# Six layers of windowed attention: query groups of all four batches packed into full units of 128 rows, ticks in quarters, PSUM banks dealt out anew

### What does this kernel compute?

```python
DEPTH, HEADS, DIM_HEAD, WINDOW, QK_SCALE = 6, 16, 64, 32, 8.0
def attn_layer(x, Wqkv, qs, ksc, Wo):        # x is shift_tokens(x): half of the features one token late
    q, k, v = split(x @ Wqkv)                # 3 x 1024 columns
    q, k = l2norm(q) * qs, l2norm(k) * ksc
    q = q * cos * scale + rotate_half(q) * sin * scale
    k = k * cos / scale + rotate_half(k) * sin / scale
    # local_attention: a query i sees the keys i-32 .. i
    sim = where(mask, -max, einsum('bhwie,bhwje->bhwij', q, look(k)) * QK_SCALE)
    out = einsum('bhwij,bhwje->bhwie', softmax(sim), look(v))
    return out @ Wo
for l in range(DEPTH):
    x = attn_layer(shift_tokens(x), ...) + x
    x = ffn_layer(x, ...) + x                # layer norm, x@W1, a * gelu(gate), @W2
```

### Which lines change?

The groups of all four batches of a layer are numbered through and packed four to a unit, so that each layer has 14, 13, 12, 11, 10, 9 query units (69) and one more key unit each (75), all full. A unit can hold groups of two batches; its queries' inputs are then copied side by side by GpSimd (`join`), its masks and rotary tables come as patterns by unit, and the result is added in pieces. Keys lie in a ring of four units; a group whose 64 keys wrap around the ring takes two matmuls per head instead of one. A tick is four slots of one projected part each, and every engine has a fixed place in the slots for each stage; the output projection falls in the tick after. Scores and outputs share the two S banks, products get four A banks; the rotated parts have a ring of five instead of four and are turned with a lag of four instead of three; norms are taken for two parts at once; the softmax scaling is done in two halves. The next layer's wqkv is loaded during attention instead of during the MLP, and the mask comes as bf16 from the host.

```diff
@@ -2728,79 +2729,92 @@
 def groups_of(n_q, window):
 
     n_groups = -(-n_q // G)
...
+    return n_groups, n_groups + window // G
+
+
+def patterns(n_groups):
+
+    return n_groups // math.gcd(n_groups, PER_UNIT)
...
+def packed_attention(chip, tag, t, heads, window, n_q, sems, first_mask, loads):
 
 
     nc = chip.nc
     PAIRS, INNER = heads // 2, heads * HD
     PARTS, GH, HALF_PAIRS = INNER // CH, CH // HD, heads // 4
     KEYS = G + window
...
+    NQ, NK = groups_of(n_q, window)
+    Q_PATTERNS, K_PATTERNS = patterns(NQ), patterns(NK)
+    NU, LAG, AHEAD, VRING, TRING, KRING, QRING = NQ, 4, 2, 2, 5, 4, TOK // P // PAIRS
+    CUT = NK * G
+    used = slice(WIN - CUT, WIN)
+
+    def groups_in(n):
+        return [(s, s // NQ, s % NQ) for s in range(n * PER_UNIT, (n + 1) * PER_UNIT)]
+
+    def pieces(n):
+        out = []
+        for b in range(BATCH):
+            here = [(s, i) for s, of, i in groups_in(n) if of == b]
+            if here:
+                out.append((b, WIN - (NQ - here[0][1]) * G, len(here) * G, (here[0][0] - n * PER_UNIT) * G))
+        return out
+
+    split_units = [n for n in range(NU) if len(pieces(n)) > 1]
+    key_of = lambda s: s + s // NQ
+    groups, last_group = [], []
     for n in range(NU):
-        for of_k, cuts, us in ((True, k_units, keys_of(n)), (False, q_units, [n % UPB])):
-            for u in us:
-                groups += [(n // UPB, of_k, *cuts[u], 0 if u == 0 else u + 4 - len(cuts), part, n) for part in range(PARTS)]
-        value_units.append([n // UPB * KPB + u for u in keys_of(n)])
+        for u in ((0, 1) if n == 0 else (n + 1,)):
+            groups += [(True, u, part) for part in range(PARTS)]
+        groups += [(False, n, part) for part in range(PARTS)]
         last_group.append(len(groups))
...
+    NG, FIRST = len(groups), last_group[0]
+    slots_at = lambda n: list(range(FIRST)) if n == -AHEAD else list(range(FIRST + PER_UNIT * (n + AHEAD - 1), FIRST + PER_UNIT * (n + AHEAD)))
+    ticks = range(-AHEAD, NU + AHEAD)
+    exists = lambda n: 0 <= n < NU
+    values_at = lambda n: n + AHEAD if n + AHEAD <= NU else None
 
     through_A, through_T = [], []
...
+    for n in ticks:
+        for k, g in enumerate(slots_at(n)):
+            through_A += [("g", g)] * (g < NG)
+            through_T += [("g", g - LAG)] * (0 <= g - LAG < NG)
+            if k == 0:
+                through_A += [("o", n - 2)] * exists(n - 2)
+            if k == 1:
+                through_T += [("p", n - 1, i) for i in range(2) if exists(n - 1)]
+            if k in (2, 3) and values_at(n) is not None:
+                through_A += [("v", values_at(n), k - 2)]
+            if k == 3:
+                through_T += [("o", n - 1, i) for i in range(2) if exists(n - 1)]
     place_A = {item: k for k, item in enumerate(through_A)}
     place_T = {item: k for k, item in enumerate(through_T)}
...
-        kT = sbuf(ctx, nc, f"{tag}_kT", [P, 2, PAIRS, WIN - k_first])
-        qT = chip.x[:, :].rearrange("p (s h q) -> p s h q", s=TOK // P // PAIRS, h=PAIRS)
-        QRING = TOK // P // PAIRS
+        kT = sbuf(ctx, nc, f"{tag}_kT", [P, PAIRS, KRING * P])
+        qT = chip.x[:, :].rearrange("p (s h q) -> p s h q", s=QRING, h=PAIRS)
         vn = sbuf(ctx, nc, f"{tag}_vn", [P, 2, INNER])
         vs = sbuf(ctx, nc, f"{tag}_vs", [P, VRING, PER_UNIT, PAIRS, HD])
-        t1, t2, sq = [sbuf(ctx, nc, f"{tag}_{n}", [P, ring, GH, 2, HD // 2]) for n, ring in (("t1", GRING), ("t2", 2), ("sq", 2))]
-        ssq, rn = [sbuf(ctx, nc, f"{tag}_{n}", [P, GRING, GH]) for n in ("ssq", "rn")]
+        t1, t2, sq = [sbuf(ctx, nc, f"{tag}_{n}", [P, ring, GH, 2, HD // 2]) for n, ring in (("t1", TRING), ("t2", 2), ("sq", 2))]
+        ssq, rn = [sbuf(ctx, nc, f"{tag}_{n}", [P, 2, 2, GH]) for n in ("ssq", "rn")]
         p = sbuf(ctx, nc, f"{tag}_p", [P, 2, PAIRS, 2, KEYS])
         nmx = sbuf(ctx, nc, f"{tag}_nmx", [P, 2, 2, PAIRS])
         tot, rec = [sbuf(ctx, nc, f"{tag}_{n}", [P, 2, PAIRS, 2]) for n in ("tot", "rec")]
         pT = sbuf(ctx, nc, f"{tag}_pT", [P, 2, PAIRS, P])
         o = sbuf(ctx, nc, f"{tag}_o", [P, PAIRS, 2, HD])
         oT = sbuf(ctx, nc, f"{tag}_oT", [P, PAIRS, P])
-        A, T, S, O = [[psum(ctx, nc, f"{tag}_{n}{i}", [P, CH]) for i in range(2)] for n in "ATSO"]
-        (hb_in, late_in, h_high_in, h_low_in, proj_ps, sq_in, t1_in, t2_in, ssq_in, ln_in, rn_in, cap_in, sum_in, final_in, turn_ps, turned,
+        A = [psum(ctx, nc, f"{tag}_A{i}", [P, CH]) for i in range(4)]
+        T, S = [[psum(ctx, nc, f"{tag}_{n}{i}", [P, CH]) for i in range(2)] for n in "TS"]
+        (hb_in, late_in, h_high_in, h_low_in, joined_in, proj_ps, sq_in, t1_in, t2_in, ssq_in, ln_in, rn_in, cap_in, sum_in, final_in, turn_ps, turned,
          v_ps, v_in, v_saved, v_spread, s_ps, max_in, less_in, exp_in, tot_in, rec_in, norm_in, pt_ps, pt_in, av_ps, o_in, ot_ps, ot_in, wo_ps,
          x_in) = sems
         h_high, h_low, w_high, w_low, wo = (t[n] for n in ("h_high", "h_low", "w_high", "w_low", "wo"))
-        hb, mask, tabs, seen, vd = t["hb"], t["mask16"], t["tabs"], t["seen"], t["vd"]
-        by_head = lambda bank, n: bank[0:rows(n), :].rearrange("p (h k) -> p h k", h=PAIRS)
-        by_pair = lambda bank, n: bank[:, :].rearrange("p (h q) -> p h q", h=HALF_PAIRS)[:, :, 0:n]
+        x_high, x_low = t["x_high"], t["x_low"]
+        hb, tabs, seen, vd = t["hb"], t["tabs"], t["seen"], t["vd"]
+        mask = t["mask"][:, :, :].bitcast(BF16)
+        by_head = lambda bank: bank[:, :].rearrange("p (h k) -> p h k", h=PAIRS)
+        by_pair = lambda bank: bank[:, :].rearrange("p (h q) -> p h q", h=HALF_PAIRS)
         block = ctx.enter_context(nc.Block())
 
...
             def free_A(item):
-                k = place_A[item] - 2
+                k = place_A[item] - len(A)
                 if k < 0:
                     return
                 kind, i = through_A[k][0], through_A[k][1]
@@ -2853,68 +2863,80 @@
                 if kind == "o":
                     pe.wait_ge(ot_in, 2 * i + through_T[k][2] + 1)
 
-            def product(out, b, start, columns):
-                tokens = slice(start, start + P)
-                for i, (h, w) in enumerate(((h_high, w_high), (h_low, w_high), (h_high, w_low))):
-                    mm = nc.tensor.matmul(out, h[:, b, tokens], w[:, columns], start=i == 0, stop=i == 2)
+            def product(out, high, low, columns):
+                for i, (h, w) in enumerate(((high, w_high), (low, w_high), (high, w_low))):
+                    mm = nc.tensor.matmul(out, h, w[:, columns], start=i == 0, stop=i == 2)
                 return mm
 
             def project(g):
-                b, of_k, start, _, _, part, _ = groups[g]
+                of_k, u, part = groups[g]
                 first = INNER * of_k + part * CH
-                pe.wait_ge(h_low_in, b + 1)
+                if of_k:
+                    pe.wait_ge(h_low_in, (PER_UNIT * u + PER_UNIT - 1) // NK + 1)
+                    high, low = h_high[:, u * P:(u + 1) * P], h_low[:, u * P:(u + 1) * P]
+                elif u in split_units:
+                    k = split_units.index(u)
+                    pe.wait_ge(joined_in, 4 * (k + 1))
+                    high, low = x_high[:, k, :], x_low[:, k, :]
+                else:
+                    pe.wait_ge(h_low_in, PER_UNIT * u // NQ + 1)
+                    at = (key_of(PER_UNIT * u) + 1) * G
+                    high, low = h_high[:, at:at + P], h_low[:, at:at + P]
                 free_A(("g", g))
-                product(A[place_A["g", g] % 2][:, :], b, start, slice(first, first + CH)).then_inc(proj_ps, 1)
+                product(A[place_A["g", g] % len(A)][:, :], high, low, slice(first, first + CH)).then_inc(proj_ps, 1)
...
             def scores(n):
-                b, start, ng = unit(n)
-                j = first_mask if n % UPB == 0 else n % UPB + 3 - UPB
                 pe.wait_ge(turned, last_group[n])
                 need(pe, less_in, 2 * n)
-                m = mask[:, j, :].unsqueeze(1).broadcast_to([P, PAIRS, KEYS])
+                need(pe, o_in, 2 * (n - 1))
+                m = mask[:, first_mask + n % Q_PATTERNS, :].unsqueeze(1).broadcast_to([P, PAIRS, KEYS])
                 for r in range(2):
-                    nc.tensor.matmul(by_head(S[r], n), t["ident16"][:, 0:rows(n)], m, start=True, stop=False)
+                    nc.tensor.matmul(by_head(S[r]), t["ident16"][:, :], m, start=True, stop=False)
                 for h in range(PAIRS):
-                    for g in range(ng):
-                        k0 = start + g * G - window - k_first
+                    for g, (s, _, _) in enumerate(groups_in(n)):
+                        k0 = key_of(s) % (KRING * PER_UNIT) * G
+                        ways = [(0, k0, KEYS)] if k0 + KEYS <= KRING * P else [(0, k0, G), (G, 0, KEYS - G)]
                         for r in range(2):
-                            mm = nc.tensor.matmul(S[r][g * G:(g + 1) * G, h * KEYS:(h + 1) * KEYS],
```

(209 more changed lines are left out.)

255 lines of the change are left out of this document (85 added, 170 removed).

### What does the profiler show before the change?

How to read it: one execution, slowest core, us unless ns; L and a number is a source line. 1 busy time by engine, 2 the same in 40 slices (tenths; PEclk the granted TensorE clock), 3 DMA queues, 4 the chain that set the end, 5 groups by cost and what they waited for, 6 DMA issues and landing times. The chain is left out here.

```text
span 5069.7 us, 83035 instructions; the slowest of 8 cores (4932.8 to 5069.7 us)
## 1 busy us (share of the span) xinstructions
PE 3974.9 (78%) x30084; PEld 2320.4 (46%) x30084; DVE 2983.7 (59%) x4628; ACT 2421.4 (48%) x4964; POOL 2350.7 (46%) x2277
## 2 busy tenths in 40 slices
PE   5587777868998559858687798797887878688777
PEld 2122223322332237533476576574665657455455
DVE  5888862468885654354564564664636556266643
ACT  4556552146664136510465565564655555322655
POOL 0699960007772126503464464562735546132633
PEclk7678897875556668767677777786777878677877
DMA  1000000000000000030122122121221212100000
GB/s 38 0 0 1 0 3 19 9 3 1 0 0 5 0 19 1 7 127 17 64 80 91 36 74 87 44 85 60 83 84 55 75 62 65 57 3 1 23 19 3
DMA packets 88087, 178.16 MB, mean 35 GB/s; under 512 B 17767, under 2 KB 34351, under 8 KB 85506
## 3 DMA queue, kind: packets, MB, share of 16 engines
q1 hardware_dynamic: 86722, 169.71, 10.3%
q0 software_dynamic: 960, 3.15, 0.2%
HBM read 122.47 MB, written 50.33 MB: 34 GB/s over the span
## 5 line engine op out<-in xcount | busy, mean ns | idle before, releaser
L462 PE MATMUL L_attn_Y<-L_attn_hC,ident 128*128 128x512 f32 x768 | 585.8, 865 | 70.3 <-POOL L_attn_hC L552 69.1
L3066 POOL TENSOR_TENSOR L_ffn_l_t<-L_ffn_l_t 128x512 f32<-128x512 f32 x328 | 424.4, 1294 | 168.5 <-DVE L_ffn_l_t L3098 168.5
L2859 PE MATMUL L_ffn_l_A<-L_ffn_w_high,L_ffn_h_high 128*128 128x512 f32 x496 | 278.3, 561 | 139.8 <-DVE L_ffn_l_t L3098 74.8
L3072 POOL TENSOR_TENSOR L_ffn_l_t<-L_ffn_l_t,L_ffn_l_rn 128x512 f32<-128x512 f32 x328 | 342.5, 1044 | 49.0 <-POOL L_ffn_l_rn L3068 0.9
L486 ACT ACTIVATE L_attn_dA<-L_attn_dt,L_attn_A 128x512 f32<-128x512 f32 x384 | 265.2, 691 | 206.1 <-DVE L_attn_h L630 201.6
L545 POOL TENSOR_TENSOR L_attn_dBx<-L_attn_dtx,L_attn_BS 128x512 f32<-128x512 f32 x256 | 321.3, 1280 | 0.1
L462 PEld LDWEIGHTS L_attn_Y<-L_attn_hC,ident 128*128 128x128 f32 x768 | 155.0, 246 | 310.5 <-issue 155.0
L3124 DVE TENSOR_TENSOR x_window<-x_window,L_ffn_l_A 128x128 f32<-128x128 f32 (+3 forms) x80 | 21.6, 270 | 448.6 <-PE L_ffn_l_A L2936 448.6
L2880 PE MATMUL L_ffn_l_T<-ident,L_ffn_l_t 128*128 128x128 f32 x1312 | 239.4, 314 | 50.5 <-POOL L_ffn_l_t L3072 47.8
L630 DVE TENSOR_TENSOR_SCAN L_attn_h<-L_attn_dA,L_attn_h,L_attn_dBx 128x512 f32<-128x512 f32 x192 | 241.6, 1278 | 46.4 <-ACT L_attn_dA L486 24.4
L630 DVE TENSOR_TENSOR_SCAN L_attn_h<-L_attn_dA,L_attn_dBx 128x512 f32<-128x512 f32 x192 | 232.7, 1219 | 58.5 <-issue 30.8
(11 more groups left out here) (441 smaller groups left out, 10365.6 us busy)
## 6 DMA issues: line engine op xcount, KB each, us to landing
L_ffn_l_vs<-L_ffn_vd SPq DMA_DIRECT2D x552, 128.0 KB
L_ffn_vd<-L_ffn_l_vn SPq DMA_DIRECT2D x64, 512.0 KB, 2.9
w_L_ffn_wqkv<-in_L_ffn_wqkv SPq DMA_DIRECT2D x6, 1536.0 KB, 6.5
w_L_ffn_wo<-in_L_ffn_wo SPq DMA_DIRECT2D x6, 512.0 KB, 7.0
w_L_ffn_tabs<-in_L_ffn_tabs SPq DMA_DIRECT2D x6, 512.0 KB, 8.0
w_L_ffn_w<-in_L_ffn_w SPq DMA_DIRECT2D x8, 384.0 KB, 3.1
L_ffn_vd<-L_ffn_l_vn SPq DMA_DIRECT2D x8, 384.0 KB, 3.0
x<-in_xT SPq DMA_DIRECT2D x1, 2048.0 KB, 9.1
```

The lines of the kernel that those rows point to most:

```text
L462: nc.tensor.matmul(Y[o][:, half(s)], chip.ident[:, :], hC[:, k % HC, :], start=state(s) == 0, stop=state(s) == NS - 1).then_inc(Y_ps, 1)
L2859: mm = nc.tensor.matmul(out, h[:, b, tokens], w[:, columns], start=i == 0, stop=i == 2)
L3066: nc.gpsimd.tensor_tensor(here, here, t2[:, g % 2, :, :, :], ALU.add).then_inc(sum_in, 1)
L3072: nc.gpsimd.tensor_tensor(flat, flat, rn[:, g % GRING, :].unsqueeze(2).broadcast_to([P, GH, HD]), ALU.mult).then_inc(final_in, 1)
```

### How fast was the old version?

| | us |
|---|---|
| time, median of 3 runs (lowest to highest) | 5008.27 (4982.88 to 5062.92) |
| profiled execution: span of its slowest core (core 6) | 5069.7 |
| spans of its 8 cores | 4932.8 to 5069.7 |
| TensorE busy (share of the span) | 3974.9 (78%) |
| VectorE busy | 2983.7 (59%) |
| ScalarE busy | 2421.4 (48%) |
| GpSimd busy | 2350.7 (46%) |

### Did it help?

New time over old: 0.917, so faster.

The changed kernel took 4617.34 us (median of 4 runs, lowest 4566.21) against 5002.64 us (median of 4, lowest 4982.88): ratio 0.917, 95% interval 0.910 to 0.923.

What follows compares the result with a forecast made beforehand. The prediction took TensorE's work and the waits just before it to bound the attention blocks: 5008 us less 140 for work, less 85 for waits, plus 35 for ends and shared banks, gave 4818; it predicted 4815 us, range 4730 to 4900.

Steps and rivals of the forecast that it cites:

- The premise that TensorE's work sets the time: Six attention blocks of one stack: TensorE is the limit, busy 18.3 to 18.4 us of every 20, other engines 11.5 to 13.9.
- The fewer parts: TensorE's work in the stack: parts to project fall from 328 to 288, saving 128 us of its time, some 140 of flow.
- The waits: Ahead of TensorE: four A banks and the longer lag take most of 74.8 and 47.8 us, about 85 us.
- Each wait was priced as if it could be taken away by itself: TensorE's waits: 74.8 us on A banks and 47.8 for GpSimd mostly go; 59.3 us on T banks stays.
- The ends: Pipeline's end in six layers: a tick longer each; with shared S banks coupling scores to outputs, a cost of 35 us.
- The feared side: Shared score and output banks: TensorE waits for VectorE and ScalarE, over 3 us per tick; about 5030 us, no separate chance.
- The clock as a rival for the gain: Granted clock in the stack's flow, 0.81 before: a denser TensorE could be granted less, widening the upper side; no separate chance.

### Why was the prediction wrong: the way was right, the size half of what came?

The forecast was 4815 us with a range of 4730 to 4900; the kernel took 4617.34 us (median; ratio 0.917, 0.910 to 0.923). The forecast saved 190 us and the change saved about 400.

A part is one projected block of 512 columns of a unit of 128 rows, the flow of a layer runs from its first rotation to its last, and its end from there to the last addition to x. The lag is the number of parts between projecting one and transposing it, the old order is that of work in a tick before, norms for pairs are norms taken for two parts at once, and the later scaling is that GpSimd scales a part two parts after it added its halves, which came with them. Core 2's traces are compared unless another core is named.

**Main cause of the outcome.** Three amounts, all in the one stack of six layers. Packing the groups of four batches into full units takes away 40 of 328 projected parts: with the packing alone the kernel saved 145 us (lowest run 4831.64 against 4976.63 us). The remaining 288 parts went from 4.00 to 3.40 us each, 170 us on core 2, because four product banks, the longer lag and the new order of work lifted TensorE's waits together: its idle time in the six flows, 235 us before and 229 us with the packing alone, fell to 132 us. The ends of the six layers shrank from 289 to 221 us, 68 us.

**The premise that TensorE's work sets the time: wrong.** It rested on TensorE being busy 18.3 to 18.4 us of 20. That was on a core granted a clock of 0.81 there. The flow of the first layer before, on core 2 and on core 6 (columns: stretch, its length, then busy us of TensorE, its weight loads, VectorE, ScalarE and GpSimd with instruction counts, granted clock, DMA share, GB/s):

```profile
2378.00:2640.00 262.00, 216.21 (x3880) 167.25 (x3878) 178.85 (x291) 162.10 (x371) 179.28 (x199) 0.87 0.25 76
```

```profile
2461.00:2727.00 266.00, 229.85 (x3879) 180.45 (x3878) 179.71 (x291) 162.90 (x371) 179.24 (x199) 0.76 0.24 75
```

The same work took 262 us at 0.87 and 266 us at 0.76. TensorE's busy time grew by 13.6 us, and 9.6 us of that vanished in its idle time, 45.8 us on core 2 and 36.2 on core 6. Over the six flows core 6 took 1333 us and core 2 1311 us, with TensorE busy for 1137 and 1076 us: 61 us more busy time made the flows 22 us longer. An engine whose slower clock lengthens the flow so little is not what sets it alone: the hand-overs between the engines did most of it.

**The fewer parts, forecast as 140 us: right.** 145 us with packing alone; the part stayed at 4.01 us.

**The waits, forecast to give 85 us: right way, half the size; this is the term that failed most.** The forecast let the waits for product banks and for GpSimd's scaled parts fall. It kept in full the wait on the transposes' banks, since these stay two, and gave nothing for the wait beside it, for ScalarE's copy of the outputs, which was 60.1 us on the core that it read. A part got 0.6 us shorter, 170 us, twice the term. In the six flows the wait for product banks fell from 78.3 to 24.7 us. The wait for GpSimd's scaled parts did not fall there but rose from 20.8 to 43.2 us; its fall is in the ends. The wait on the transposes' banks went from 75.4 us to nothing without a bank more, and that for the outputs from 35.6 us to nothing. Before, TensorE turned the outputs right after the last rotated part of a tick, and had to wait until ScalarE had copied that part out of its bank:

```profile
2531.95 0.66 PE L2880 MATMUL L_ffn_l_T<-ident,L_ffn_l_t 128*128 128x128 f32 x4
2533.14 0.66 PE L2929 MATMUL L_ffn_l_T<-ident,L_ffn_l_o 128*128 128x128 f32 x4 [0.54 <-ACT L_ffn_l_o L3012]
2535.31 1.12 PE L2929 MATMUL L_ffn_l_T<-ident,L_ffn_l_o 128*128 128x128 f32 x4 [1.52 <-ACT L_ffn_l_kT L2990]
```

In the changed kernel the products of a value part stand between the two:

```profile
2510.39 0.60 PE L2900 MATMUL L_ffn_l_T<-ident,L_ffn_l_t 128*128 128x128 f32 x4
2510.74 0.48 PE L2868 MATMUL L_ffn_l_A<-L_ffn_w_high,L_ffn_h_high 128*128 128x512 f32 x1
2511.06 0.39 PE L2868 MATMUL L_ffn_l_A<-L_ffn_w_high,L_ffn_h_low 128*128 128x512 f32 x1
2511.29 0.40 PE L2868 MATMUL L_ffn_l_A<-L_ffn_w_low,L_ffn_h_high 128*128 128x512 f32 x1
2511.53 0.71 PE L2951 MATMUL L_ffn_l_T<-ident,L_ffn_l_o 128*128 128x128 f32 x5
```

That this place ended the wait is read from the two orders and was not tried by itself. The failed step is to read a wait on a bank as a want of banks.

**Each wait was priced as if it could be taken away by itself: wrong.** With the banks of the change alone the kernel saved nothing (4982.77 against 4976.63 us): the wait for product banks went, and the wait for GpSimd grew from 61.0 to 129.1 us. The other way round, taking one ingredient out of the changed kernel put a part back to nearly 4 us: 3.97 us with two product banks (4744.61 us), 3.96 us with a lag of three (4744.89 us). With packing, banks and lag in the old order a part took 3.93 us, and 3.75 us when the norms for pairs and the later scaling on GpSimd came too. There TensorE waited 191.4 us for GpSimd's scaled parts, against 43.6 us in the changed kernel, and only 10.4 us on the transposes' banks: it came to them later. Two product banks and the short lag are limits at almost the same pace of 3.96 to 3.97 us, and the old order is one at 3.75 us or more, so the 0.6 us show only when all are lifted. The norms for pairs count less: without them the changed kernel still ran at 3.51 us a part. The later scaling was taken out of no kernel by itself. Before, GpSimd waited 347.3 us for ScalarE's norms between adding a part's halves and scaling it, and with the later scaling this wait is gone; but a part is then scaled later, and some of the need for a lag of four may come from that. No run shows how much.

**The ends, forecast with the shared banks as a cost of 35 us: wrong sign.** The ends gave 68 us. The extra tick was counted as time, but in the last ticks the engines have nothing else to do and the length is set by what waits for what. With the old order and all else changed the six ends took 300 us; every kernel with the new order had 219 to 226. At the end of the first layer on core 2, before:

```profile
2640.36 0.66 PE L2880 MATMUL L_ffn_l_T<-ident,L_ffn_l_t 128*128 128x128 f32 x4 [1.96 <-POOL L_ffn_l_t L3072]
2642.98 1.11 PE L2880 MATMUL L_ffn_l_T<-ident,L_ffn_l_t 128*128 128x128 f32 x4 [1.96 <-POOL L_ffn_l_t L3072]
2647.45 1.12 PE L2880 MATMUL L_ffn_l_T<-ident,L_ffn_l_t 128*128 128x128 f32 x4 [3.35 <-POOL L_ffn_l_t L3072]
```

and after:

```profile
2593.10 0.66 PE L2900 MATMUL L_ffn_l_T<-ident,L_ffn_l_t 128*128 128x128 f32 x4
2593.60 1.06 PE L2959 MATMUL L_ffn_l_A<-L_ffn_l_oT,w_L_ffn_wo 128*128 128x128 f32 x8
2594.49 0.60 PE L2900 MATMUL L_ffn_l_T<-ident,L_ffn_l_t 128*128 128x128 f32 x4
```

Before, the last parts were turned one behind the other, each waiting for GpSimd (7.3 us in brackets); after, each has its slot and other work of TensorE, here half an output projection, between it and the next. Over the six ends TensorE's wait for GpSimd's scaled parts fell from 40.2 to 0.4 us, and its idle time from 90 to 45 us.

**The feared side, scores and outputs in the same two banks, over 3 us in each of 69 ticks: no such cost seen.** The changed kernel shares them and runs at 3.40 us a part; with the banks dealt out anew on the kernel before, the mixes waited 9.4 us in all for the softmax to have read the next scores. In the changed kernel the mixes waited 43.0 us for which the trace names no releaser (15.6 before, 16.1 with the banks alone), so up to that much may be such a cost.

**The clock as a rival for the gain: a small share of it.** In the first layer's flow core 2 was granted 0.87 before and 0.95 after. Over the six flows TensorE was busy for 3.22 us and idle for 0.80 us of a part with the packing alone, at 0.87, and busy for 2.94 and idle for 0.46 us in the changed kernel, at 0.93. So nearly half of the shorter part is busy time for the same work. But a higher clock did not bring it by itself. The changed kernel with two product banks had 0.93 in the first layer's flow and still took 3.97 us a part, since idle time (0.92 us of a part) filled what the busy time (3.05 us) gave:

```profile
2396.00:2627.00 231.00, 178.85 (x3858) 140.85 (x3857) 159.19 (x258) 136.94 (x274) 158.29 (x170) 0.93 0.27 89
```

What the clock is worth can be read in the changed kernel with norms by part: cores 0 and 1, granted 0.83 over the six flows, took 1037 and 1036 us for them, cores 2 and 3, granted 0.93, took 1012 and 1005 us. By that the step from 0.87 to 0.93 gives some 17 us of the 170, an estimate.

Open is which single place in the new order carries its 180 us (scores between two projections, softmax scaled in halves, values between the last rotated part and the outputs, outputs projected a tick later), and what the later scaling on GpSimd gives or costs: they were not tried one by one.

### What carries over to other kernels?

Several small waits ahead of one engine can be limits at the same pace; taking one away moves the engine to the next, so price them together, and try the set before giving up on a member that alone gave nothing. To see whether the busiest engine sets the pace, compare two cores with different granted clocks: if the slower clock mostly eats idle time, it doesn't. A wait for a buffer may be cured by other work put between the instruction that fills it and the one that needs it free, and not only by one more buffer. Before pricing a change from waits, list every wait of the engine in the steady flow and at the ends apart: here the same wait rose in the one and went away in the other.

### What did the runs show of the hardware?

The granted clock was 0.81 at most in core 6's steady flow before (20 us windows from 2500 to 2740 us), between the two levels of 1.2 and 2.4 GHz, while core 2 on the other die had stretches of 10 us at 1.00. The Trainium skill, "TensorE: Matmul & The Clock Gate", section "Seeing it yourself", tells of a limiter that takes a whole die to 13/16 of the clock (81.2%) once a third of its cores starts dense matmuls. The level of core 6's 0.81 agrees. But in the changed kernel core 5 ran at 1.00 with TensorE busy 18.40 and 19.05 us of 20, and the other three cores of its die, busy 18.21 to 19.37 us in the same two windows, were granted 1.00 too. So four cores with TensorE that busy did not by themselves bring the limit here.
